# A graph network on one core: the first iteration gathers rows of x and normalizes them itself

### What is the reference?

```python
edge_index = jnp.stack([src, dst])
h = jnp.maximum(_layernorm(x, axis=-1), 0.0)
x = x + _L0_gnn_ref(h, edge_index, edge_attr_128, ...)
h = jnp.maximum(_layernorm(x, axis=-1), 0.0)
x = x + _L1_gnn_ref(h, edge_index, ...)
# _L0_gnn_ref:
msg_in = jnp.concatenate([x[src], edge_attr], axis=-1)
msg = jax.nn.relu(msg_in @ W_msg + b_msg)
summed = jax.ops.segment_sum(msg, dst, num_segments=n)
mean_msg = summed / jnp.maximum(counts, 1.0)[:, None]
h = jnp.concatenate([x, mean_msg], axis=-1) @ W_upd + b_upd
...
return jax.nn.relu(layernorm(h) * gamma + beta + x)
# _L1_gnn_ref, twice: out[d] = sum over edges of (h @ W)[s] * dinv[s] * dinv[d], + b
```

### Which lines change?

The gathers of the first iteration read x instead of `y_table`. Their rows get statistics and a scale and shift on VectorE, are transposed on TensorE, get the relu in ScalarE's copy, and are multiplied by `W_msg` and given the bias in the group's own accumulation (`join_x`), in place of the identity matmul. This and the making of y, now in thirteen units of four tiles, stand in one common sequence of steps in the prologue; GpSimd waits for the stored y only ahead of iteration 1. The messages of iteration 0 are thereby all done in the prologue, and its pass through the common loop holds the cell counts and, at its end, the first group of iteration 1. The table `fields` is gone: the cell windows read pairs (target, source) that are laid out with the inputs, and VectorE splits the source in two more operations an iteration. The window starts come from comparisons of two digits (25 high, 32 low values) and small products in place of 784 numbers a sample. The weights of the message are loaded ahead of the others. The diff, cut to its core:

```diff
+                for u in range(NU):
+                    sp.wait_ge(y_added, u + 1)
+                    tiles = tiles_of(u)
+                    sp.dma_start(y_table[tiles.start * P:tiles.stop * P, :].rearrange("(t p) f -> p t f", p=P),
+                                 y_rows[u % YB][:, 0:width_of(u), :]).then_inc(y_stored[u % YB], 16)
+                    if u == NU - 6:
+                        sp.wait_ge(s_start, 2)
+                        sp.dma_start(starts_table[:, :], starts_i).then_inc(s_stored, 16)
+                    if u == NU - 5:
+                        sp.wait_ge(s_stored, 16)
+                        sp.dma_start(window_starts[:, :], starts_table[:, :].rearrange("(a h) l -> a (h l)", a=1)[:, 0:NW])\
+                          .then_inc(s_starts, 16)
+                    if u >= NU - 4:
+                        if u == NU - 4:
+                            sp.wait_ge(s_starts, 16)
+                        c = u - (NU - 4)
+                        load_keys(0, 0, range(c * WINDOWS // 4, (c + 1) * WINDOWS // 4))
                 over_iterations(sp, emit)
                 load_last_columns()
                 for t in range(NT - 2):
                 pool.memset(ident, 0.0).then_inc(s_pc, 1)
...
                 def emit(k, q, i):
+                    if k == 1:
+                        for u in range(YB):
+                            pool.wait_ge(y_stored[u], 16 * len(range(u, NU, YB)))
                     pool.wait_ge(src_in[q], i * 16 + 16)
+                    table = y_table if k else x
                     for n, c in enumerate(groups_of(k)):
                         if not is_first(k, 1):
                             pool.wait_ge(joined, k * NG - NG + (n + 1))
                         pool.sem_inc(stood, 1)
                         for t in range(c):
-                            pool.indirect_dma_start(gathered[n][:, t, :], None, y_table[:, :],
+                            pool.indirect_dma_start(gathered[n][:, t, :], None, table[:, :],
                                                     bass.IndirectOffsetOnAxis(
                                                         ap=src_rows[:, q, n * GT + t:n * GT + t + 1], axis=0))\
                                 .then_inc(group_in[n], 16)
-                for u in range(YB):
...
+                    statistics(0)
+                    statistics(1)
+                    scale(0)
+                    scale(1)
+                    set_iota()
+                    statistics(2)
+                    scale(2)
+                    split_samples()
+                    statistics(3)
+                    scale(3)
+                    compare_samples()
+                    for v in range(2 * NG + 12):
+                        if v < NU:
+                            add_row(v)
+                        if v in (1, 3, 5):
+                            statistics(4 + v // 2)
+                            scale(4 + v // 2)
+                        if v == 4:
+                            set_bases()
+                            for m in range(4):
+                                find_columns(0, 0, 0, m)
+                            count_covered(0)
+                        if v == 7:
+                            set_starts()
+                        if v == NU:
+                            set_rest()
+                        if v >= NU and (v - NU) % (2 * SG) == 0 and v < NU + 2 * NG:
+                            add_sums(0, (v - NU) // (2 * SG))
+                        if v >= 7 and v % 2 == 1 and v < 7 + 2 * NG:
+                            edge_hots(0, 0, 0, (v - 7) // 2)
+                        if v >= 4 and v % 2 == 0 and v < 4 + 2 * NG:
+                            normal_x((v - 4) // 2)
+                        if v >= 2 and v % 2 == 0 and v < 2 + 2 * NG:
+                            statistics_x((v - 2) // 2)
...
+                def add_row(u):
+                    dve.wait_ge(y_products, u + 1)
+                    if u >= YB:
+                        dve.wait_ge(y_stored[u % YB], 16 * (u // YB))
+                    if u == 0:
+                        dve.wait_ge(s_wm, 16 * 3)
+                    w = width_of(u)
+                    dve.tensor_tensor(y_rows[u % YB][:, 0:w, :], y_acc[u % 2][:, 0:w * D]
+                                      .rearrange("p (t f) -> p t f", f=D), over(bm_sb[:, :], w), ALU.add)\
                        .then_inc(y_added, 1)
...
+                def statistics_x(n):
+                    of, to = moments_of_x(n)
+                    dve.wait_ge(group_in[n], 16 * GT)
+                    if n < NB:
+                        dve.wait_ge(y_scales, n + 1)
+                    else:
+                        dve.wait_ge(x_scaled, n - NB + 1)
+                    for t in range(GT):
+                        last = dve.bn_stats(of[:, t, :], gathered[n][:, t, :])
+                    last.then_inc(x_stats, 1)
+                    dve.wait_ge(x_stats, n + 1)
+                    for t in range(GT):
+                        last = dve.bn_aggr(to[:, t, :], of[:, t, :])
+                    last.then_inc(x_moments, 1)
+                def normal_x(n):
+                    dve.wait_ge(x_rooted, n + 1)
+                    dve.reciprocal(x_scales[:, n % 2, :], x_roots[:, n % 2, :]).then_inc(x_inverse, 1)
+                    dve.wait_ge(x_inverse, n + 1)
+                    dve.scalar_tensor_tensor(x_shifts[:, n % 2, :], moments_of_x(n)[1][:, :, 0], -1.0,
+                                             x_scales[:, n % 2, :], ALU.mult, ALU.mult).then_inc(x_scaled, 1)
+                    dve.wait_ge(x_scaled, n + 1)
+                    for t in range(GT):
+                        last = dve.tensor_scalar(gathered[n][:, t, :], gathered[n][:, t, :], x_scales[:, n % 2, t:t + 1],
+                                                 x_shifts[:, n % 2, t:t + 1], ALU.mult, ALU.add)
+                    last.then_inc(x_normal, 1)
...
+                    dve.tensor_copy(low_f, low_i).then_inc(s_sample, 1)
+                def compare_samples():
+                    dve.wait_ge(s_sample, 5)
+                    dve.tensor_tensor(is_below, over(iota[0:SP_, 0:HIGHS], SAMPLES), wide(high_f, HIGHS), ALU.is_gt)\
+                       .then_inc(s_less, 1)
+                    dve.tensor_tensor(is_less, over(iota[0:SP_, 0:LOWS], SAMPLES), wide(low_f, LOWS), ALU.is_gt)\
+                       .then_inc(s_less, 1)
+                def set_starts():
+                    dve.wait_ge(s_sum, 1)
+                    dve.tensor_scalar(starts_f, starts_bank[0:HIGHS, 0:LOWS], float(STRIDE), float(-STRIDE), ALU.mult,
+                                      ALU.add).then_inc(s_start, 1)
+                    dve.wait_ge(s_start, 1)
+                    dve.tensor_scalar(starts_i, starts_f, 0.0, float(E - WEDGES), ALU.max, ALU.min).then_inc(s_start, 1)
                 def find_columns(k, q, i, m):
...
                         ins = dve.tensor_tensor(d, d, window_base[:, :, :], ALU.subtract)
                     if m == 6:
-                        ins = dve.tensor_scalar(inside, d, 0.0, None, ALU.is_ge)
+                        ins = dve.tensor_scalar(tile, keys[:, q, :, :, 1], 7, None, ALU.logical_shift_right)
                     if m == 7:
-                        ins = dve.scalar_tensor_tensor(inside, d, float(SUB), inside, ALU.is_lt, ALU.mult)
+                        ins = dve.tensor_scalar(inside, d, 1.0, None, ALU.is_ge)
                     if m == 8:
-                        ins = dve.tensor_tensor(d, d, keys[:, q, :, :, 1], ALU.add)
+                        ins = dve.scalar_tensor_tensor(inside, d, float(SUB + 1), inside, ALU.is_lt, ALU.mult)
                     if m == 9:
+                        ins = dve.scalar_tensor_tensor(d, tile, float(SUB), d, ALU.mult, ALU.add)
+                    if m == 10:
+                        ins = dve.scalar_tensor_tensor(key_low[:, q, :, :], tile, float(-P), keys[:, q, :, :, 1], ALU.mult,
+                                                       ALU.add)
+                    if m == 11:
                         ins = dve.tensor_tensor(cell_of[:, q, :, :], d, inside, ALU.mult)
...
+                        ahead = after(k, q, i, n)
+                        if ahead and ahead[0]:
+                            edge_hots(*ahead)
                         between(k, q, i, n, 2)
...
+                    for v in range(2 * NG + 12):
+                        if v in root_of:
+                            root(root_of[v])
+                        if v >= 10 and v % 2 == 0 and v < 10 + 2 * NG:
+                            copy_x((v - 10) // 2)
+                        if v < NU:
+                            normal(v)
+                        if 1 <= v <= NU:
+                            copy_turned(v - 1)
+                        if v >= 5 and v % 2 == 1 and v < 5 + 2 * NG:
+                            root_x((v - 5) // 2)
+                        if v >= 11 and v % 2 == 1 and v < 11 + 2 * NG:
+                            messages(0, (v - 11) // 2, GT)
```

(143 more changed lines are left out.)

233 lines of the change are left out of this document (81 added, 152 removed).

### What did one profiled run look like?

How to read it: one execution, slowest core, us unless ns; L and a number is a source line. 1 busy time by engine, 2 the same in 40 slices (tenths; PEclk the granted TensorE clock), 3 DMA queues, 4 the chain that set the end, 5 groups by cost and what they waited for, 6 DMA issues and landing times.

```text
span 2203.2 us, 53424 instructions
## 1 busy us (share of the span) xinstructions
PE 1862.8 (85%) x16237; PEld 1420.4 (64%) x16237; DVE 1470.4 (67%) x7329; ACT 1021.4 (46%) x2333; POOL 1529.6 (69%) x1574
## 2 busy tenths in 40 slices
PE   4599888888887988987888988988988888888877
PEld 3277666666665666665666766766666666666766
DVE  6577666767667666676766766776776776776531
ACT  5065454554544554554544544554454454454300
POOL 1777777777777777777777777777777777777200
PEclk9699998999999998999998998999999999999898
DMA  7344444444445445445446445445446446445894
GB/s 195 100 138 133 137 124 128 133 131 128 129 133 144 132 119 149 130 121 152 132 119 166 124 128 162 125 136 158 124 134 165 132 132 166 131 136 157 297 372 169
DMA packets 283118, 326.02 MB, mean 148 GB/s; under 512 B 157817, under 2 KB 220451, under 8 KB 282701
## 3 DMA queue, kind: packets, MB, share of 16 engines
q1 hardware_dynamic: 225018, 216.33, 32.7%
q0 software_dynamic: 50016, 102.53, 17.2%
q10 hardware_dynamic: 7792, 3.69, 0.6%
HBM read 275.83 MB, written 46.54 MB: 146 GB/s over the span
## 4 chain that ended last, share of the span: by engine, by line
POOL 60%; issue 20%; PE 12%; DMA 4%; DVE 1%; SPq 1%; POOLq 0%; ACT 0%; DVEq 0%; ACTq 0%
POOL work L541 60%; DMA work<-y_table,src_rows 3%; PE bank L1248 2%; PE cell_banks L1424 2%; PE cell_banks L1257 2%; PE bank L1240 1%; PE bank L1270 1%; DMA fields<-spare 1%; PE bank L1424 1%; PE bank L1457 1%; PE bank L1360 0%; SPq L407 0%; PE bank L1289 0%; POOLq L539 0%; SPq L409 0%
## 5 line engine op out<-in xcount | busy, mean ns | idle before, releaser
L541 POOL DMA_INDIRECT work<-y_table,src_rows x1563 | 1522.3, 974 | 523.1 <-issue 469.1
L1248 PE MATMUL bank<-work,wu_cat 128*128 128x512 f32 (+1 forms) x782 | 465.8, 679 | 239.0 <-DMA work<-y_table,src_rows 238.3
L711 DVE TENSOR_SCALAR cell_hot<-cell_key,cell_of 128x392 bf16<-128x392 f16 x2352 | 648.3, 330 | 12.4 <-PE cell_banks L1257 5.3
L1115 ACT ACTIVATE cells<-cell_banks 128x784 fp8e4<-128x784 f32 x392 | 323.1, 824 | 589.0 <-PE cell_banks L1257 589.0
L1240 PEld LDWEIGHTS bank<-wm_bot,work 128*128 128x128 f32 x3126 | 448.6, 207 | 206.9 <-issue 206.9
L1257 PE MATMUL cell_banks<-cell_hot,low_hot 128*128 128x392 bf16 x2352 | 475.4, 340 | 22.1 <-DVE low_hot L714 22.1
L714 DVE TENSOR_SCALAR low_hot<-iota_b,keys 128x128 bf16<-128x128 bf16 x2352 | 488.8, 279 | 0.0
L1240 PE MATMUL bank<-wm_bot,work 128*128 128x128 f32 x3126 | 448.4, 291 | 0.0
L1101 ACT ACTIVATE msgs<-bank 128x512 f32<-128x512 f32 x391 | 233.7, 598 | 448.0 <-PE bank L1248 446.1
L1270 PEld LDWEIGHTS bank<-hot,msgs 128*128 128x128 f32 x3126 | 405.3, 193 | 30.7 <-issue 5.2
L1270 PE MATMUL bank<-hot,msgs 128*128 128x48 f32 x3126 | 388.6, 267 | 2.4 <-DVE aggT L725 2.4
(11 more groups left out here) (238 smaller groups left out, 1110.7 us busy)
## 6 DMA issues: line engine op xcount, KB each, us to landing
work<-in_edges_T SPq DMA_DIRECT2D x195, 512.0 KB
adjacency<-cells SPq DMA_DIRECT2D x47, 784.0 KB
work<-y_table,src_rows POOLq DMA_INDIRECT x1563
keys<-fields SPq DMA_DIRECT2D x784, 4.5 KB
work<-adjacency SPq DMA_DIRECT2D x15, 784.0 KB, 9.8
aggT<-adjacency SPq DMA_DIRECT2D x9, 784.0 KB, 10.6
spare<-adjacency SPq DMA_DIRECT2D x9, 784.0 KB, 8.8
hT<-adjacency SPq DMA_DIRECT2D x8, 784.0 KB, 8.7
```

Source lines behind the costliest of these rows:

```text
L541: pool.indirect_dma_start(gathered[n][:, t, :], None, y_table[:, :], bass.IndirectOffsetOnAxis(ap=src_rows[:, q, n * GT + t:n * GT + t + 1 ...
L711: dve.tensor_scalar(cell_hot[:, w % HB, t, :], cell_key[:, :], cell_of[:, q, w, t:t + 1], None, ALU.is_equal)
L1115: act.activation(cells[:, q, :, 2 * p:2 * p + 2, :].rearrange("p a w d -> p w a d"), pair.rearrange("p w (a d) -> p w a d", d=SUB), ACT.Co ...
L1248: pe.matmul(pm[n % 2][:, 0:c * D], ident, gathered[n][:, 0:c, :].rearrange("p t f -> p (t f)"), start=False, stop=True).then_inc(joined, 1)
```

### How fast was the old version?

| what | value |
|---|---|
| time, median of 3 runs | 2211.78 us (2207.93 to 2213.25) |
| profiled execution's own time | 2204.87 us, span 2203.2 us |
| mean granted TensorE clock | 0.936 of full speed |
| busy: TensorE matmul / VectorE / GpSimd / ScalarE | 85% / 67% / 69% / 46% of the span |
| chain that ended last | GpSimd 60%, issue 20%, TensorE 12%, DMA 4% |
| costliest single piece of that chain | DMA of `fields`, 22.35 us from 56.92 us on |

### What was expected?

GpSimd's gathers were taken to bound the kernel. y at 60 us, groups to 97 us and a 29 us pass put iteration 1's first join at 126 instead of 140 us: 2211.8 - 14 = 2197 us, range 2178 to 2211 us.

### Faster or slower?

The kernel now needs 0.71% less time.

The changed kernel takes 2196.93 us (median of 5 runs, 2182.96 to 2202.03) against 2211.73 us (5 runs): 0.9929 of the time before, 95% interval 0.9912 to 0.9946, 14.8 us less. The profiled execution after, the fastest of its runs, has a span of 2180.4 us against 2203.2 us, 22.8 us less; its mean granted clock is 0.945.

What follows compares the result with a forecast made beforehand.

Steps and rivals of the forecast that it cites:

- The pace of the loop: Main loop: GpSimd's gathers, one every 1.28 us, 41 us per iteration of 32, set the pace; the other engines keep up.
- Most of the early start is given back: Prologue to iteration 2: gathers start at about 6 us, winning up to 50 us; waits before iteration 2 take most back.
- GpSimd's idle time: Before iteration 1's first join: GpSimd, done with iteration 1 at about 104 us, idles some 20 us.
- The terms: Prologue and first pass: y stored at 60 us, groups joined by 97 us, first join at about 126 us instead of 140.
- The last y: Prologue, interleaved with work on the gathered x: the last y is stored at an estimated 60 us.
- The groups of iteration 0: Prologue after y is stored: seven groups, sixteen matmuls of 0.31 us each, 5 us a group, take 37 us, to 97 us.
- The first pass: Loop's first pass: 48 pairs of one-hots at 0.33 + 0.28 us take 29 us before iteration 1's first join.
- What the gain is due to: Prologue: iteration 0 gathering x instead of waiting for stored y brings iteration 1's first join forward, giving 14 us.
- the lost `fields` table: Prologue's chain of waits: dropping this table's 22 us is covered by the same shift and not counted again.

### Why the time came out as predicted, for partly the wrong reason

**The pace of the loop: held, to within some microseconds.** The step said that gathers, one every 1.28 us, set the loop, so a lead won ahead of iteration 2 is kept. In the changed kernel the gathers from the 65th to the last take 1914.9 us, 1.278 us each, with no wait over 0.32 us. The lead of 25.4 us at the 65th gather is 20.4 us at the last one and 22.8 us in the span, because the pace of the kernel before was 1.275 us. Over all traces it lies between 1.274 and 1.280 us, which over 1498 gathers is up to 8.4 us.

**Most of the early start is given back: held.** The step was that starting the gathers at about 6 us wins up to 50 us and that the first pass of the loop, which holds only cell counts before iteration 1's first join, takes most of it. The first gather came 44.6 us earlier, iteration 2's first 25.4 us earlier in one execution and 17.8 us in another. GpSimd's idle time was to be some 20 us ahead of iteration 2; it was 20.2 us ahead of iteration 1, for y, and 7.1 us ahead of iteration 2 (21.5 and 13.0 us in the other execution). Letting iteration 1 gather x as well, so that it needn't wait for y, took 14.9 us off the start of iteration 1 and nothing off that of iteration 2 (126.0 us against 124.7 us). Making the first pass longer, by 48 compares on VectorE, moved that gather by 12.0 us and the time by 12.6 us.

**The terms: off both ways.** The gathers were said to start at about 56 us before; they started at 52.4 us. The last y was to be stored at 60 us, and the gathers that need it began at 69.0 us. The groups of iteration 0 were to take another 37 us, to 97 us (seven groups at the stated 5 us are 35 us); at 4.7 us each, VectorE's last sum of them stood at 94.5 us, 25.5 us after the 69.0 us. The two errors nearly cancel. The first pass was to take 29 us, and from VectorE's last sum to the gather it released it took 22.6 us, for two reasons. Neighbouring one-hots overlap in VectorE: a window's three of 128x392 last 0.78 us and not three times 0.33 us. And TensorE makes the join behind 14 of the 16 windows, 42 pairs, and not behind all 48. So iteration 2's first gather, predicted for 126 us, came at 117.1 us in one execution and at 124.7 us in another, in which TensorE ran part of the prologue at 1.2 GHz. Before, it started at 142.5 us and not at about 140 us. That these terms give 14 us, next to the 14.8 us measured, is in part luck.

**What the gain is due to: wrong.** The prediction laid the 14 us to the gather of x, took the start at 56 us for the time that y needs, and set the lost `fields` table aside as covered by the same shift. The loads of `dst` and `src` (the edges' targets and sources, from which `fields` was made) were not in its sum. Yet the kernel before with the new tables alone, gathering y in iteration 0 as ever, took 2188.9 us where the kernel before took 2203.6 us on the same chip, 14.7 us less (0.9933); the whole change took 2189.2 us there (0.9930). **The main cause of the measured gain is the DMA traffic that the tables no longer need in the prologue**: with the two loads of 0.8 MB put back, that kernel returned from 0.9933 to 0.9973, and with the 2.4 MB store put back as well to 0.9992. The loads are worth about 8.8 us (to some 4 us) and the store about 4.2 us (to some 3 us), together 13.0 of the 14.7 us. The loads stood ahead of the stores of y in SyncE's queue, and so those landed 6.2 us after their issue (median) in place of 3.0 us, and the first gather came at 52.4 us in place of 43.2 us. The new tables alone bring iteration 2's first gather to 128.1 us. On top of that the gather of x, the units of four tiles and the interleaved prologue brought it to 124.7 us in one execution and to 117.1 us in another, and the medians show nothing of it. They start the gathers 35.4 us earlier than the tables alone (7.8 us against 43.2 us), but the shared prologue has y stored only at 69.0 us in place of 43.2 us, and its first pass holds iteration 2 back.

**What stays open.** That the tables alone give the whole gain, within the noise, is shown; what the gather of x would give on the old tables is not, as no run has that half alone. When the changed kernel was run again it was 3.3 us ahead of the tables alone at the 65th gather, and 0.1 us at the last one (2036.3 against 2036.4 us); the gathers' mean pace differs by some 2 ns, and no run says why. With the new tables and the two loads put back the pace was 1.280 us, so that in the traces this kernel is 5.2 us ahead of the one before at the 65th gather and 1.7 us behind it at the last one, while its median is 0.9973 of the time before. The worth of the loads therefore rests on the medians and on the start of iteration 2 (128.1 to 137.3 us), not on the ends of the traces. The changed kernel's own runs spread over 19 us when first measured and over 6.5 us when run again. One stretch of TensorE at 1.2 GHz explains 6 us between two executions; for the other runs there is no trace.

### What carries over to other kernels?

When an engine that sets the pace waits for a table to be stored, look at the time from issue to landing of those stores and at what the same queue issued ahead of them: here inputs that were needed only later cost about 9 us. When a change has two halves, one of which plainly hits the bottleneck, run the other half alone before laying the gain to the first. An earlier start is worth only what the next gate lets through, and a change that makes the critical engine start early may also move that gate, as sharing the engines with y did here.

### What was not expected of the hardware?

The loads and the store with 125 rows use only part of the DMA engines. In the kernel before, while only the store of `fields` and the gathers run (60 to 78 us), the queue of the store (q1: packets, MB, share of 16 engines) shows:

```profile
q1 hardware_dynamic: 110, 2.11, 28.3%
q0 software_dynamic: 379, 0.78, 15.8%
```

28.3% of 16 is 4.5 engines, for 2.11 MB in 18 us, 117 GB/s. With the two loads put back, the 40 slices of 0.725 us from 21 to 50 us (busy share of the DMA engines in tenths, then GB/s) show the same:

```profile
DMA  8999999999999753333333994359989699995059
GB/s 192 301 240 246 240 212 249 223 255 240 204 247 332 267 202 143 132 126 129 116 124 130 329 332 170 105 174 308 280 246 309 206 295 294 306 304 155 13 157 290
```

From the 16th to the 22nd slice the share stands at 0.3 and the rate at 116 to 143 GB/s, as if about five engines finished the loads while stores of y were waiting; the landing of the loads themselves the trace does not show. The Trainium skill (DMA: Bandwidth & Descriptors, "Why a DMA increments its semaphore by 16 and not by 1") says that such a copy runs on the largest number of engines up to 16 that divides the slowest dimension of both its sides, which is 5 for 125 rows; the share in both traces (28.3% and 0.3) agrees. The Trainium skill (DMA: Bandwidth & Descriptors, "Queues, rings and completion order") says that on each engine descriptors of SyncE's queue are consumed in ring order. The late landing of the stores behind the loads agrees: 6.2 us against 3.0 us. No run here changed the number of rows, so whether the few engines or the 1.6 MB hold the stores up is not shown.

The granted clock of TensorE, too, differed between two executions of the changed kernel: 0.50 from 72 to 84 us in the second, 1.00 from 72 to 84 us in the first, after a wait of 1.9 us for VectorE in both.

A gather took longer while VectorE was busy with the making of `fields` and its compares: in the kernel before the first one took 4.7 us and the next fifteen 1.00 to 1.11 us, and from the 17th on, when VectorE's compares were over, 0.94 to 0.98 us. No run here takes this cost apart from the rest.
